# Cross attention in a decoder: masked keys moved from VectorE to ScalarE, masked values written as their own columns alone, loop written out

**Profile.** The page is one execution under the profiler, slowest core; times in us unless marked ns, Lnnn a source line. Parts: engine busy times, 40 slices in busy tenths (PEclk is TensorE's granted clock), DMA queues, the critical chain, the costliest instruction groups (busy, mean ns, idle before and its releaser), DMA issues. The chain is left out here.

```text
span 3392.9 us, 51509 instructions
## 1 busy us (share of the span) xinstructions
PE 2707.9 (80%) x16584; PEld 1611.8 (48%) x16584; DVE 2475.4 (73%) x3903; ACT 1719.3 (51%) x3206; POOL 1928.1 (57%) x1747
## 2 busy tenths in 40 slices
PE   7867888798698817778778777757999999997555
PEld 5645555455455502333333333324777777776222
DVE  6878888555333336999999999995666666665777
ACT  7746666533122216556566566543444444443665
POOL 5457777466455636777877777761333333333444
PEclk9979999799899958989999999999999999999555
DMA  6810000011144433343343333320000000000000
GB/s 209 336 21 17 17 18 17 2 38 36 56 130 134 115 99 150 125 150 137 126 150 137 126 138 137 138 87 7 3 5 5 3 5 5 5 3 1 10 19 22
DMA packets 130122, 249.21 MB, mean 73 GB/s; under 512 B 41058, under 2 KB 97911, under 8 KB 109315
## 3 DMA queue, kind: packets, MB, share of 16 engines
q1 hardware_dynamic: 119250, 228.98, 20.0%
q0 software_dynamic: 9088, 16.94, 1.5%
q10 hardware_dynamic: 1584, 0.79, 0.1%
HBM read 189.34 MB, written 59.13 MB: 73 GB/s over the span
## 5 line engine op out<-in xcount | busy, mean ns | idle before, releaser
L1799 POOL TENSOR_TENSOR s_drive<-s_du,s_b_sb 128x1024 f32<-128x1024 f32 x256 | 602.4, 2356 | 232.8 <-DVE s_state_ps L2025 231.3
L2138 PE MATMUL s_y_ps<-s_read,w_ident 128*128 128x512 f32 x1024 | 521.5, 639 | 200.7 <-DVE s_read L2039 200.6
L2025 DVE TENSOR_TENSOR_SCAN s_state_ps<-s_decay_ps,s_drive 128x512 f32<-128x512 f32 x512 | 600.1, 1218 | 78.3 <-ACT s_decay_ps L1932 59.0
L1932 ACT ACTIVATE s_decay_ps<-s_delta,neg_rate 128x508 f32<-128x508 f32 x512 | 348.3, 686 | 359.7 <-DVE s_state_ps L2025 359.5
L2138 PEld LDWEIGHTS s_y_ps<-s_read,w_ident 128*128 128x128 f32 x1024 | 191.2, 200 | 514.1 <-DVE s_read L2039 324.3
L2039 DVE TENSOR_TENSOR s_read<-s_state_ps,s_c_sb 128x1024 f32<-128x1024 f32 x256 | 313.5, 1224 | 8.9
L2361 ACT ACTIVATE c_pT<-c_turn_ps 77x512 f32<-77x512 f32 x256 | 148.8, 586 | 244.5 <-PE c_turn_ps L2562 244.5
L2317 POOL TENSOR_TENSOR c_p<-c_p,c_norm 128x1232 f32<-128x1232 f32 x64 | 143.9, 2249 | 154.4 <-DVE c_norm L2442 154.4
L1422 POOL DMA_INDIRECT m_y_scratch<-e_y,e_index x156 | 152.8, 979 | 134.8 <-DVE e_index L1456 56.3
L747 ACT ACTIVATE b_pT<-b_turn_ps 77x512 f32<-77x512 f32 x256 | 145.3, 590 | 122.0 <-PE b_turn_ps L872 122.0
L2295 POOL TENSOR_TENSOR x<-c_xs,w_c_bo 128x128 f32<-128x128 f32 x64 | 30.9, 484 | 303.4 <-DVE c_xs L2402 303.4
(11 more groups left out here) (367 smaller groups left out, 6493.5 us busy)
## 6 DMA issues: line engine op xcount, KB each, us to landing
s_b_sb<-s_bc_scratch SPq DMA_DIRECT2D x64, 1024.0 KB, 4.6
s_c_sb<-s_bc_scratch SPq DMA_DIRECT2D x64, 1024.0 KB, 4.7
m_rows_scratch<-fill SPq DMA_DIRECT2D x33, 1040.0 KB, 27.1
e_w<-in_m_we_dram SPq DMA_DIRECT2D x39, 384.0 KB
e_xg<-m_rows_scratch SPq DMA_DIRECT2D x39, 260.0 KB
k_y<-m_y_scratch SPq DMA_DIRECT2D x32, 256.0 KB, 3.6
out_dram<-q_result SPq DMA_DIRECT2D x16, 256.0 KB, 2.3
x<-in_x_dram SPq DMA_DIRECT2D x13, 256.0 KB, 2.8
```

The costliest lines, as they stand in the source:

```text
L1799: nc.gpsimd.tensor_tensor(drive[:, n % 2, :, :], du[:, s, :, :], b_sb[:, n, :].unsqueeze(1).broadcast_to([128, halves, GT]), ALU.mult).the ...
L1932: nc.scalar.activation(decay[:, m, :, 1:], delta[:, s, m, :].rearrange("p (b t) -> p b t", t=T)[:, :, 1:], ACT.Exp, scale=core.neg_rate[:, ...
L2025: nc.vector.tensor_tensor_scan(state[:, h, :], decay[:, h, :, :].rearrange("p b t -> p (b t)"), drive[:, n % 2, h, :], 0.0, ALU.mult, ALU. ...
L2138: last = nc.tensor.matmul(y_ps[:, m, :], core.ident[:, :], read[:, n % deep, m, :], start=False, stop=(n == states - 1))
```

**Timings so far.**

| what | value |
| --- | --- |
| median of three runs | 3385.43 us (3382.64 to 3385.87) |
| the profiled execution | 3394.66 us |
| its span | 3392.9 us |
| busy TensorE, VectorE, ScalarE, GpSimd | 80%, 73%, 51%, 57% |
| masked keys of this stage, first and last start | 189.3 and 622.1 us |
| VectorE busy, 425 to 481 us | 49.58 of 56 us |
| TensorE busy, same stretch | 44.88 of 56 us |
| GpSimd busy, same stretch | 42.08 of 56 us |
| ScalarE busy, same stretch | 37.70 of 56 us |

**Reference program.**

```python
x = _layernorm(x + _L0_xattn_ref(x, ctx, ctx, fside, mask, Wq, bq, Wk, bk, Wv, bv, Wo, bo))
# x (64, 128, 128), ctx (64, 77, 128), fside and mask (64, 128, 77)
qh = (q @ Wq + bq).reshape(b, n, 16, 8).transpose(0, 2, 1, 3)
kh = (k @ Wk + bk).reshape(b, -1, 16, 8).transpose(0, 2, 1, 3)
vh = (v @ Wv + bv).reshape(b, -1, 16, 8).transpose(0, 2, 1, 3)
scores = einsum('bhnd,bhmd->bhnm', qh * 8 ** -0.5, kh) + fside[:, None] + mask[:, None]
ctx = einsum('bhnm,bhmd->bhnd', softmax(scores), vh)
return ctx.transpose(0, 2, 1, 3).reshape(b, n, 128) @ Wo + bo
```

**Patch.** Three things change. The masked keys are made by four ScalarE activations, one for each j, with the mask as scale and mask times bias as bias, placed between the third and the fourth copy of p; before, VectorE made them in one operation. The masked values are no longer a product with a mask over 4 x 128 columns: the buffer is zeroed once, and each item's 128 columns are copied to the places where they are not masked; the weights of the mix then start at a column that depends on j. All engines' steps are written out instead of running in a loop.

```diff
--- before.py
+++ after.py
@@ -598,7 +598,8 @@
         xT = sb("b_xT", [128, slots, 128])
         qT = sb("b_qT", [128, slots, 128])
         k_own = sb("b_k_own", [128, slots, per, S2])
-        v_own = sb("b_v_own", [S2, slots, per, 128])
+        v_own = sb("b_v_own", [S2, slots, per * 128])
+        k_bias = sb("b_k_bias", [128, per])
         p = sb("b_p", [128, slots, heads, S2])
         pT = sb("b_pT", [S2, per, quads, 128])
         top = sb("b_top", [128, slots, heads])
@@ -614,7 +615,7 @@
         y_ps = s_ps[:, quads - 1, 384:512]
         scores = s_ps[:, :, 0:per * S2].rearrange("p r (j s) -> p r j s", s=S2)
 
-        prepared = sig("b_prepared")
+        prepared = sig("b_prepared", 3)
         loaded = sig("b_loaded", 48)
         side_ready = sig("b_side_ready")
         x_normed = sig("b_x_normed")
@@ -645,12 +646,7 @@
 
         def around(eng, step):
 
-            for i in range(-5, 5):
-                step(i, i % slots)
-            with eng.Fori(5, B - 10, slots) as i:
-                for k in range(slots):
-                    step(i + k, (1 + k) % slots)
-            for i in range(B - 7, B + 1):
+            for i in range(-5, B + 1):
                 step(i, i % slots)
 
         open_signals(nc, signals, [core.landed["b"]])
@@ -736,6 +732,17 @@
                 nc.scalar.activation(qT[:, s, :], q_ps, ACT.Identity,
                                      bias=core.w["b_bq"][:, 0:1]).then_inc(q_ready.sem, 1)
 
+            def keys(i, s):
+
+                if i == 0:
+                    act.wait_ge(prepared.sem, prepared.at(0, 2))
+                if behind(i, slots):
+                    act.wait_ge(scored.sem, scored.at(i - slots, 1))
+                for j in range(per):
+                    last = nc.scalar.activation(k_own[:, s, j, :], k_ps, ACT.Identity, bias=k_bias[:, j:j + 1],
+                                                scale=core.w["head_mask"][:, j:j + 1])
+                last.then_inc(k_ready.sem, 1)
+
             def exp(i, s):
                 act.wait_ge(lowered.sem, lowered.at(i, 1))
                 nc.scalar.activation(p[:, s, :, :], p[:, s, :, :], ACT.Exp).then_inc(exped.sem, 1)
@@ -762,6 +769,8 @@
                         copy_p(i, s, j)
                     if j == 1 and on(i, 4):
                         copy_q(i + 4, s)
+                    if j == 2 and on(i, 4):
+                        keys(i + 4, s)
                 if on(i, 2):
                     exp(i + 2, (s + 2) % slots)
                 if on(i, 0):
@@ -775,21 +784,20 @@
         def _(dve):
             nc.vector.scalar_tensor_tensor(shift[:, :], core.mean[:, :], -1.0, core.rstd[:, :],
                                            ALU.mult, ALU.mult).then_inc(prepared.sem, 1)
-
-            def keys(i, s):
-                dve.wait_ge(q_ready.sem, q_ready.at(i, 1))
-                if behind(i, slots):
-                    dve.wait_ge(scored.sem, scored.at(i - slots, 1))
-                nc.vector.scalar_tensor_tensor(
-                    k_own[:, s, :, :], k_ps.unsqueeze(1).broadcast_to([128, per, S2]),
-                    core.w["b_bk"][:, :], core.w["head_mask"][:, :].unsqueeze(2).broadcast_to([128, per, S2]),
-                    ALU.add, ALU.mult).then_inc(k_ready.sem, 1)
+            nc.vector.tensor_tensor(k_bias[:, :], core.w["head_mask"][:, :],
+                                    core.w["b_bk"][:, 0:1].broadcast_to([128, per]),
+                                    ALU.mult).then_inc(prepared.sem, 1)
+            nc.vector.memset(v_own[:, :, :], 0.0).then_inc(prepared.sem, 1)
 
             def values(i, s):
+                dve.wait_ge(k_ready.sem, k_ready.at(i, 1))
+                if i == 0:
+                    dve.wait_ge(prepared.sem, prepared.at(0, 3))
                 if behind(i, slots):
                     dve.wait_ge(mixed.sem, mixed.at(i - slots, per))
-                nc.vector.tensor_tensor(v_own[:, s, :, :], v_ps.unsqueeze(1).broadcast_to([S2, per, 128]),
-                                        core.w["b_v_mask"][0:S2, :, :], ALU.mult).then_inc(v_ready.sem, 1)
+                own = v_own[:, s, :].rearrange("p (j r c) -> p j r c", j=per, r=quads)[:, :, :, 0:dk]
+                nc.vector.tensor_copy(own, v_ps.rearrange("p (r j c) -> p j r c", r=quads, j=per)
+                                      ).then_inc(v_ready.sem, 1)
 
             def bias_max(i, s):
                 dve.wait_ge(scored.sem, scored.at(i, 1))
@@ -826,7 +834,6 @@
                 if on(i, 1):
                     sums(i + 1, (s + 1) % slots)
                 if on(i, 4):
-                    keys(i + 4, s)
                     values(i + 4, s)
 
             around(dve, step)
@@ -881,7 +888,8 @@
                 pe.wait_ge(pT_ready.sem, pT_ready.at(i, j + 1))
                 for r in range(quads):
                     cols = slice(32 * r, 32 * r + 32)
-                    last = nc.tensor.matmul(c_ps[cols, :], v_own[:, s, j, cols], pT[:, j, r, :],
+                    first = 32 * r + (128 - dk) * j
+                    last = nc.tensor.matmul(c_ps[cols, :], v_own[:, s, first:first + 32], pT[:, j, r, :],
                                             start=(j == 0), stop=(j == per - 1))
                 last.then_inc(mixed.sem, 1)
 
@@ -3110,7 +3118,7 @@
 
 WEIGHTS = {
     "a": ["ident", "a_wqkvT", "upper", "a_wuvT", "a_woutT"],
-    "b": ["b_wq", "b_wk", "b_wv", "b_wo", "b_bq", "b_bk", "b_bv", "b_bo", "b_v_mask", "head_mask"],
+    "b": ["b_wq", "b_wk", "b_wv", "b_wo", "b_bq", "b_bk", "b_bv", "b_bo", "head_mask"],
     "m": ["m_router", "m_bias", "m_earlier", "m_w1", "m_w3", "m_w2", "m_ids", "m_region",
           "m_tile_of", "m_tile_end"],
     "s": ["s_bo", "s_b_in", "s_A_log", "s_conv_w", "s_taps", "s_conv_b", "s_D", "s_w_in",
@@ -3156,7 +3164,6 @@
         "b_bq": c(i["L0_xattn_bq"].reshape(128, 1)),
         "b_bk": c(i["L0_xattn_bk"].reshape(128, 1)),
         "b_bv": c(i["L0_xattn_bv"].reshape(128, 1)),
-        "b_v_mask": c(np.tile((np.arange(128) // 8 % 4 == np.arange(4)[:, None]).astype(np.float32), (128, 1, 1))),
         "b_bo": c(np.tile(i["L0_xattn_bo"], (128, 1))),
         "head_mask": head_mask,
```

**After the run.** New time over old: 1.0115, so slower.

The changed kernel takes 3425.32 us (median of 6 runs, 3419.18 to 3434.53), the kernel before 3385.99 us beside it (3382.64 to 3397.93, 6 runs). The ratio is 1.0115, with a 95% interval from 1.0095 to 1.0134: slower by 39 us.

The account below looks back on a forecast made before the run. The prediction took each item to be bound by a 6.9 us ring through TensorE and ScalarE, with no engine full. From 3385.4 us, 32 for the items less 9 for the loop gave 3408 us, range 3375 to 3435.

Parts of the forecast that it names:

- a ring through ScalarE and TensorE: Each item runs through TensorE's turn and transposes, then ScalarE's last copy, exp, context copy and normalisation, taking 6.9 us.
- The price of four activations: Masked keys on ScalarE between third and fourth copy of p: 1.0 to 1.3 us, 0.7 to 0.9 us new.
- What comes back when GpSimd's division is in time: TensorE's hold-up behind the turn of xs, from the ring through VectorE and GpSimd, disappears: 0.24 us an item back.
- What writing the loop out gains: Loop branches removed: 0.13 us over 52, 7 us, perhaps 10; the sum takes off 9 us.
- The item's term: Added ScalarE time less what comes back in each item: about +0.5 us, over 64 items +32 us.
- The way to a faster kernel that the prediction named: Activations mostly fit ScalarE's 0.35 us wait; freed VectorE gives 0.2 us an item, loop 9: 3363 us; chance of faster 0.24.

**Why the prediction had the direction and missed the size.**

Forecast were 3408 us, 23 more than before; measured were 3425.32, 39 more. The main cause of the measured 39 us is the place of the masked keys. Four ScalarE activations between the third and the fourth copy of the transposed p lie in the ring copy, exp, context copy, normalisation, turn, transposes, which sets the time of each of the 64 items of this stage; they made the regular item longer, 6.84 to 7.13 us, and with them came more items at a lower TensorE clock, 16 in place of 6. With the keys back on VectorE and the rest of the change kept, the kernel took 3379.18 us, 0.9941 of the kernel before; with the same four activations one copy earlier, ahead of the third, where ScalarE waited anyway, 3379.24 us, 0.9960 (the kernel before took 3395.47 us beside these two); in the place the change gave them, 1.0115.

- That an item is bound by a ring through ScalarE and TensorE, and that no engine is full: right. The distance of the third and the fourth copy grew from 0.95 to 1.70 us, with 2.40 us from there to the next turn on both sides.
- The price of four activations, estimated at 1.0 to 1.3 us, of which 0.7 to 0.9 us new: right. They took 1.31 us, and 0.75 us of it was new. The Trainium skill, "ScalarE: Activation LUTs", section "What ACT_TABLE_LOAD costs", has 186 ns plus 0.833 ns an element, 93 ns more for each operand that is a pointer, and 93 ns of overlap back to back: an estimate of 436 ns for these. The trace shows 407 ns each, and (1.31 - 0.407)/3 = 0.30 us from start to start; the measurement decides.
- What comes back when GpSimd's division is in time, put at 0.24 us: this term was mis-sized. It was read from TensorE's idle time behind the turn of xs. But in a regular item the transposes began 0.55 us after the turn's start in the kernel before and 0.17 us in the changed one, so the division had held them up by 0.38 us and not by the 0.23 us of idle time shown there; with 0.08 us more on the way to the third copy, 0.46 us came back. So the regular item grew by 0.75 - 0.46 = 0.29 us (6.84 to 7.13 in the median) and not by 0.5: 63 x 0.29 = 18 us, where the sum had 32.
- What writing the loop out gains, put at 7 to 10 us: this step failed. Between 343 and 455 us the keys were 7.03 us apart on average, against 6.9 in the one trip looked at, and the difference was put down to loop boundaries. Single distances show 6.92 us at a boundary against 6.84, 13 x 0.08 = 1 us in all; the mean was raised by two items of 8.4 us in that stretch, whose mean granted clock was 0.80 (378.67 to 387.08 and 393.61 to 401.96 us), where the item between them had 1.00. With the loop alone put back, the changed kernel had the ratio 1.0133 (1.0080 to 1.0186), not apart from 1.0115. A mean over a stretch had been read as a cost of the one thing in it that was to be removed.
- What the sum had no term for: TensorE's clock. After the change 16 items were over 8 us and stood 25.3 us above the median together, before 6 with 8.9 us: 16 us more. In the one of them looked at closely the granted clock was 0.50 of full speed, the level of 1.2 GHz, for 3.2 us, and over each of the 16 its mean was 0.62 to 0.81. Two further matmuls an item in TensorE's wait, of no use to the result, left the item at 7.13 us, but took the long items from 16 to 2 and the ratio from 1.0115 to 1.0032. The Trainium skill, "TensorE: Matmul & The Clock Gate", Part 1, section "What's actually happening", says that the throttled state is the default and activity releases it; by that rule, a longer wait of TensorE can cost a second time, in the clock, and the 16 long items without the two matmuls against 2 with them agree.

The sum in place of the predicted one: 18 us for the longer regular item and 16 us for the slower clock, less 1 us for the loop boundaries that are gone, 33 to 34 us, against 469.5 - 435.8 = 33.7 us between the first and the last item. The prediction's 23 us came of 32 for the item, 9 back for the loop and nothing for the clock. The item's term was 14 us too high, while the loop's gain was 8 us too high and the clock's 16 us were missing: misses of opposite sign hid part of each other, and that the forecast came as near as 17 us owes that much to luck. Of the 39 us of the whole, 5 are not assigned: the profiled executions differ in the other stages by more than that. Which waits of TensorE are followed by the lower clock and which aren't stays open too: the same 1.33 us wait stood ahead of items at full speed.

The way to a faster kernel that the prediction named, a freed VectorE letting the item shrink, exists: with the keys back on VectorE, and also with them on ScalarE one copy earlier, the item is 6.61 us, 0.23 below before. The change missed it only by where the activations were put: the waits that they could have filled were 0.80 us ahead of the third copy and 0.35 us ahead of the fourth, and behind the third copy only the second of these is left.

**What to carry to other kernels.**

Before work is moved to the engine with the lowest busy share, find the ring that sets the step and see how much waiting that engine has behind the place where the work would go and before the ring's next steps: the same 1.3 us of activations made a kernel of ratio 1.0115 with 0.35 us of waiting to fill, and one of 0.9960 a copy earlier with 0.80 and 0.35 us. Take the cost of a repeated event (a loop boundary) from single distances and not from the mean of a stretch, and look at the granted clock of the stretch before naming a cause. If a change makes TensorE wait longer in each step, count the clock as a term of its own.

**What the runs showed that was not expected.**

- More TensorE work made a kernel faster: two 128x384 matmuls an item, 1.56 us of TensorE, brought the ratio from 1.0115 to 1.0032; the granted clock in the window from 313 to 369 us was 1.00, where it had been 0.81.
- The price of a loop boundary depends on what else bounds the item: 0.08 us in the kernel before (6.92 against 6.84), 0.35 us with the keys on ScalarE (7.48 against 7.13).
- VectorE's masked keys, the same instruction on the same shapes, took 535 ns in the median in the kernel before and 449 ns with the narrow values and the written-out loop. Why is open.
